# Both cross-attention layers: scores of four head quarters in one go, reciprocal behind the second half's shift, output projection half a sequence later

## The diff under test

Three things move, in both layers alike; no instruction is added or dropped.

- `scores` makes all four quarters of a sequence in one call: four 32-row products, then four masking products; each half's signal follows its second masking product. It waits for the shifts of both halves of the sequence before. It stands behind the first `turn` of the h = 0 slot.
- On VectorE the reciprocal and `cT` go from the head of the h = 1 slot to its end, behind that slot's shift.
- `project_out` goes from the h = 1 slot to the head of the next sequence's h = 0 slot, ahead of `turn` and `scores`; residual add and statistics go to the head of VectorE's h = 0 slot.

```diff
-                def scores(u):
-                    if u.h == 0:
-                        pe.wait_ge(s["q_ready"], u.n + 1)
...
-                    if due(u.k - 1):
-                        pe.wait_ge(s["sub_ready"], u.k - 1)
-                    for e in range(Q2):
-                        rows = slice(32 * (Q2 * u.h + e), 32 * (Q2 * u.h + e) + 32)
-                        mm(ps[u.h][:, e, 0:QK], qT[u.p][rows, :], kd[u.p][rows, :, :], start=True, stop=False)
...
-                    ins.then_inc(s["s_mm"], 1)
+                def scores(b):
+                    pe.wait_ge(s["q_ready"], b.n + 1)
...
+                    if due(2 * b.n):
+                        pe.wait_ge(s["sub_ready"], 2 * b.n)
+                    for q in range(NQ):
+                        rows = slice(32 * q, 32 * q + 32)
+                        mm(ps[q // Q2][:, q % Q2, 0:QK], qT[b.p][rows, :], kd[b.p][rows, :, :], start=True, stop=False)
+                    for q in range(NQ):
+                        rows = slice(0, 128) if full_mask else slice(32 * q, 32 * q + 32)
+                        ins = mm(ps[q // Q2][:, q % Q2, 0:QK], fill[rows, :], bc(out_of[b.p][rows, :], 1, QH),
+                                 start=False, stop=True)
+                        if q % Q2 == Q2 - 1:
+                            ins.then_inc(s["s_mm"], 1)
...
                 def slot(u):                                   # TensorE
                     last = u.seq.plus(-1)
-                    if u.plus(2).real():
-                        scores(u.plus(2))
+                    if u.h == 0 and u.seq.plus(-2).real():
+                        project_out(u.seq.plus(-2))
                     if u.real():
                         turn(u)
                     if u.h == 0:
+                        if u.seq.plus(1).real():
+                            scores(u.seq.plus(1))
                         if u.seq.plus(2).real():
                             project_in(u.seq.plus(2))
                         if last.real():
                             values(last)
                     else:
-                        if last.real():
-                            project_out(last)
                         if u.seq.plus(3).real():
                             turn_x(u.seq.plus(3))
...
                 def slot(u):                                   # VectorE: pieces moved whole
-                    if u.h == 1 and o.real():                  # reciprocal, cT of o = seq - 1
...
+                    if u.h == 0 and v.real():                  # residual add, statistics of v = seq - 2
...
                     if u.h == 0 and n.real():                  # normalised x of seq + 3
...
+                    if a.real():                               # maxima and shift of half u + 2
...
-                    if u.h == 1 and o.real():                  # residual add, statistics of o
...
+                    if u.h == 1 and o.real():                  # reciprocal, cT of o = seq - 1
```

More of the change, by code:

```diff
@@ new lines, in scores @@
+                def scores(b):
+                    pe.wait_ge(s["q_ready"], b.n + 1)
+                    pe.wait_ge(s["kd_ready"], b.n + 1)
+                    pe.wait_ge(s["out_of_ready"], b.n + 1)
+                    if isinstance(b.n, int) and b.n == 0:
+                        pe.wait_ge(s["fill_ready"], 1)
+                    if due(2 * b.n):
[9 more added lines that the diff above has]
+                            ins.then_inc(s["s_mm"], 1)
@@ L1125, in slot @@
                     a = u.plus(2)
-                    m, n, o = u.seq.plus(2), u.seq.plus(3), u.seq.plus(-1)
-                    if u.h == 1 and o.real():
[L1128 to L1153, removed]
+                    m, n, o, v = u.seq.plus(2), u.seq.plus(3), u.seq.plus(-1), u.seq.plus(-2)
@@ new lines, in slot @@
+                    if u.h == 0 and v.real():
+                        i = bass.ds(v.n, 1)
+                        dve.wait_ge(s["o_mm"], v.n + 1)
+                        dve.wait_ge(s["xb_ready"], v.n + 1)
+                        V.tensor_tensor(S.x[:, i, :], S.x[:, i, :], bc(pyo[:, T:2 * T], 1, 1), ALU.add
+                                        ).then_inc(s["x_ready"], 1)
+                        dve.wait_ge(s["x_ready"], v.n + 1)
+                        V.bn_stats(S.bn[:, i, :], S.x[:, i, :]).then_inc(s["stats"], 1)
@@ L1168, in slot @@
                                         ).then_inc(s["out_of_ready"], 1)
-                    if u.h == 1 and o.real():
[L1170 to L1176, removed]
+                    if a.real():
+                        sc = ps[a.h][:, :, 0:QK].rearrange("p e (i k) -> p e i k", k=TC)
+                        dve.wait_ge(s["s_mm"], a.k + 1)
+                        if due(a.k - 3):
+                            dve.wait_ge(s["sub_ready"], a.k - 3)
+                        V.tensor_reduce(top[a.p][a.h][:, :].rearrange("p (e i) -> p e i", i=QH), sc, AX.X, ALU.max
+                                        ).then_inc(s["top_ready"], 1)
@@ new lines, in slot @@
+                    if a.real():
+                        dve.wait_ge(s["top_ready"], a.k + 1)
+                        if due(Q2 * (a.k - 3)):
+                            dve.wait_ge(s["pt_mm"], Q2 * (a.k - 3))
+                        V.tensor_tensor(pr[a.p][a.h][:, :, :].rearrange("p (e i) k -> p e i k", i=QH), sc,
+                                        bc(top[a.p][a.h][:, :].rearrange("p (e i) -> p e i", i=QH), 3, TC),
+                                        ALU.subtract).then_inc(s["sub_ready"], 1)
@@ new lines, in slot @@
+                    if u.h == 1 and o.real():
+                        dve.wait_ge(s["y_mm"], o.n + 1)
+                        if due(o.n):
+                            dve.wait_ge(s["cT_ready"], o.n)
+                        V.reciprocal(rden[:, :], pyo[:, 2 * T:3 * T]).then_inc(s["rden_ready"], 1)
+                        dve.wait_ge(s["rden_ready"], o.n + 1)
+                        if due(o.n):
+                            dve.wait_ge(s["o_mm"], o.n)
+                        if full_mask:
+                            V.tensor_tensor(cT[:, :], rden[:, :], pyo[:, 0:T], ALU.mult).then_inc(s["cT_ready"], 1)
+                        else:
+                            V.scalar_tensor_tensor(cT[:, :], rden[:, :], some[:, bass.ds(o.n, 1)], pyo[:, 0:T],
+                                                   ALU.mult, ALU.mult).then_inc(s["cT_ready"], 1)
```

## The program it belongs to

```python
def _L0_xattn_ref(x, memory, memory_mask, Wq, bq, Wkv, bkv, Wout, bout):
    q = x @ Wq + bq
    k, v = jnp.split(memory @ Wkv + bkv, 2, axis=-1)
    ...
    scores = jnp.einsum('bhqd,bhkd->bhqk', q_h * DK ** (-0.5), k_h)
    mask0 = memory_mask[:, None, :, :] == 0            # one row of 77 for a sequence
    attn = jax.nn.softmax(jnp.where(mask0, -jnp.inf, scores), axis=-1)
    ctx = jnp.einsum('bhqk,bhkd->bhqd', jnp.where(mask0, 0.0, attn), v_h)
    ...
    return ctx @ Wout + bout
def _L1_xattn_ref(Q, K, V, mask, Wq, bq, Wk, bk, Wv, bv, Wo, bo):
    ...                                                # the same, mask of 128 x 77 for a sequence
    return out @ Wo.T + bo
x = x + _L0_xattn_ref(_layernorm(x), ctx_1024, mask_Bx1xS2_if1, ...)
...
x = x + _L1_xattn_ref(_layernorm(x), ctx_1024, ctx_1024, mask_Bx1xSxS2_ik0, ...)
```

## Baseline

| | |
|---|---|
| time, median of 3 (lowest to highest) | 2363.31 us (2358.45 to 2364.55) |
| profiled execution: its own time, span | 2367.75 us, 2365.9 us |
| busy over the span | PE 86%, DVE 78%, ACT 59%, POOL 60% |
| granted TensorE clock, mean | 0.939 |
| first cross layer: writes of `cT` | 32, from 1008.4 to 1213.2 us |
| second cross layer: writes of `cT` | 32, from 1978.5 to 2184.8 us |
| 1140 to 1200 us (first cross layer) | PE busy 59.22, DVE 46.51, ACT 38.26, POOL 17.36 us |
| 1960 to 2020 us (second cross layer and its approach) | PE busy 59.96, DVE 40.39, ACT 35.27, POOL 18.62 us; granted clock 0.87 |

### One profiled run, no edit

How to read it: one execution, slowest core, us unless ns; L and a number is a source line. 1 busy time by engine, 2 the same in 40 slices (tenths; PEclk the granted TensorE clock), 3 DMA queues, 4 the chain that set the end, 5 groups by cost and what they waited for, 6 DMA issues and landing times. The chain is left out here.

```text
span 2365.9 us, 44200 instructions
## 1 busy us (share of the span) xinstructions
PE 2039.7 (86%) x13760; PEld 1276.2 (54%) x13760; DVE 1852.6 (78%) x2871; ACT 1404.9 (59%) x2582; POOL 1429.4 (60%) x1094
## 2 busy tenths in 40 slices
PE   3889888888988887699988795899999989999586
PEld 1334333333433433477765793566666657777486
DVE  4999999999999999477766442888888876777544
ACT  4667666767676765166655462566666655665364
POOL 4788888888888887333237563556666542332656
PEclk7999999999999999699989897899999998999598
DMA  4222222222222222200011331000000001000442
GB/s 123 76 74 74 77 74 74 73 76 75 74 75 75 73 76 76 74 13 12 11 38 58 102 94 31 10 9 9 9 9 9 5 4 58 12 12 6 174 137 67
DMA packets 104422, 130.69 MB, mean 55 GB/s; under 512 B 33668, under 2 KB 65718, under 8 KB 103632
## 3 DMA queue, kind: packets, MB, share of 16 engines
q1 hardware_dynamic: 95600, 111.19, 16.1%
q0 software_dynamic: 8192, 17.59, 2.1%
q10 hardware_dynamic: 512, 0.53, 0.1%
HBM read 111.16 MB, written 25.20 MB: 58 GB/s over the span
## 5 line engine op out<-in xcount | busy, mean ns | idle before, releaser
L830 POOL TENSOR_TENSOR m_hc<-m_h,m_cs 128x1024 f32<-128x1024 f32 x256 | 602.8, 2359 | 166.9 <-DVE m_h L740 161.1
L740 DVE TENSOR_TENSOR_SCAN m_h<-m_da,m_pdb 128x1024 f32<-128x1024 f32 x256 | 585.2, 2286 | 27.5 <-DVE m_pdb L712 3.9
L431 PE MATMUL m_py<-m_hc,ident 128*128 128x512 f32 x1024 | 496.0, 605 | 1.7 <-POOL m_hc L830 1.7
L615 ACT ACTIVATE m_da<-m_dt,m_aneg 128x508 f32<-128x508 f32 x512 | 332.6, 710 | 125.2 <-DVE m_h L740 101.3
L712 DVE TENSOR_TENSOR m_pdb<-m_du,m_pdb 128x1024 f32<-128x1024 f32 x256 | 309.0, 1207 | 11.0 <-POOL m_du L806 9.1
L431 PEld LDWEIGHTS m_py<-m_hc,ident 128*128 128x128 f32 x1024 | 195.0, 193 | 211.7 <-issue 202.7
L1083 ACT ACTIVATE x_prT<-x_pt 77x512 f32<-77x512 f32 x256 | 138.0, 586 | 137.0 <-PE x_pt L985 136.2
L1199 POOL TENSOR_TENSOR x_kd<-x_kT,x_hm 128x308 f32<-128x308 f32 x64 | 45.1, 705 | 279.2 <-ACT x_v_raw L1095 279.2
L420 PE MATMUL m_pdb<-m_bcrow,m_sel 96*128 96x512 bf16 x256 | 100.0, 391 | 126.3 <-DVE m_h L740 125.1
L2078 POOL TENSOR_TENSOR d_r<-d_mean_sq,minus_half 128x20 f32<-128x20 f32 x32 | 113.6, 3549 | 109.0 <-DVE d_mean_sq L2049 109.0
L420 PEld LDWEIGHTS m_pdb<-m_bcrow,m_sel 96*128 96x128 bf16 x256 | 25.1, 98 | 265.2 <-DVE m_h L740 242.6
(11 more groups left out here) (308 smaller groups left out, 4469.4 us busy)
## 6 DMA issues: line engine op xcount, KB each, us to landing
m_cs<-crow SPq DMA_DIRECT2D x256, 256.0 KB, 3.1
f_row<-f_sorted SPq DMA_DIRECT2D x24, 400.0 KB, 4.1
c_row<-c_sorted SPq DMA_DIRECT2D x40, 144.0 KB, 2.3
d_back<-c_routed SPq DMA_DIRECT2D x32, 128.0 KB
f_sorted<-in_F_blank SPq DMA_DIRECT2D x9, 400.0 KB, 6.1
cw_gud<-in_C_gud SPq DMA_DIRECT2D x1, 3456.0 KB
x<-in_x SPq DMA_DIRECT2D x8, 256.0 KB, 4.8
fw_w<-in_F_w SPq DMA_DIRECT2D x1, 2048.0 KB, 8.4
```

The lines of the kernel that those rows point to most:

```text
L431: ins = mm(py[:, c, :], S.ident[:, :], hc[n % BUF][:, c, :], start=n == 0, stop=n == NS - 1)
L615: A_(dst, src, ACT.Exp, scale=aneg[:, d, c, n:n + 1]).then_inc(s["da_ready"], 1)
L740: V.tensor_tensor_scan(h[n % BUF][:, way], da[n % BUF][:, d:d + CH * GT][:, way], pdb[:, b:b + 2, :].rearrange("p c t -> p (c t)")[:, way] ...
L830: P.tensor_tensor(hc[n % BUF][:, :, :], h[n % BUF][:, :].rearrange("p (c t) -> p c t", c=CH), bc(cs[n % BUF][:, :], 1, CH), ALU.mult).then ...
```

## On the chip

The kernel now needs 0.62% more time.

| | before | after |
|---|---|---|
| time, median of 10 | 2362.95 us (nine from 2357.49 to 2369.88, one of 4445.05) | 2376.94 us (2374.66 to 2378.87) |
| ratio of after to before | | 1.0062 (95% interval 1.0050 to 1.0074) |
| profiled execution: its own time, span | 2367.75, 2365.9 us | 2377.12, 2375.3 us |
| PE busy, DVE busy | 86%, 78% | 84%, 78% |
| granted clock, mean | 0.939 | 0.943 |

The kernel became slower, by 14 us where plus 65 was forecast (2376.94 us against 2428, with a range of 2400 to 2450).

The account below looks back on a forecast made before the run. The prediction took a closed loop through VectorE and the projection to replace TensorE as the bound: 1.05 and 1.2 us more over about 30 sequences each, 67 us, less 2 for hand-overs, plus 65: 2428 us, range 2400 to 2450.

Parts of the forecast that it names:

- TensorE was the bound before, 58.98 of 60 us busy: Cross layers before the change: TensorE sets the pace, busy 58.98 of 60 us.
- The new order closes a loop through VectorE and projection: Cross layers: scores wait for turn, behind project_out, which waits for cT, made only behind both shifts of the last scores.
- A turn takes 7.65 and 7.85 us: One turn of the loop, first and second cross layer: 1.05 and 1.2 us more than before.
- TensorE would save 0.3 us a sequence: Scores and masks on TensorE: four quarters estimated at 1.35 us against 1.70, or 0.3 us a sequence.
- The pace before is 6.61 and 6.65 us: Sequence time before: 6.61 us from 31 steps in the first cross layer, 6.65 from the second layer's table row.
- Starts and ends of the layers change nothing: Layer starts and ends: no term given; the sum counted only about 30 sequences in each layer.
- the 67: Both cross layers: 1.05 and 1.2 us more a sequence over about 30 sequences each, 67 us in all.
- 2 us more: Whole sum: 2 us taken off for hand-overs counted twice, leaving plus 65 us.
- The strongest way to the other side: Cross layers: four row groups at once, VectorE overlaps better, TensorE bound about 6.3 us a sequence, 2345 us; faster 0.06.

Follow-up runs that it names:

- both chains cut: Against the changed kernel: project_out moved behind scores on TensorE, residual add and statistics moved behind normalised x and out_of on VectorE; 2341.47 us, ratio to before 0.9897.
- the two moves alone: Changed kernel with scores one half at a time again; reciprocal, cT and project_out stay moved; one run, 2649.77 us against 2361.24 before.

## Afterwards

### Why the direction was right and the size more than four times too large

**Main cause of the outcome.** The change replaced a pace set by TensorE's work by one set by a closed chain: scores of four quarters, maxima and shifts of both halves, reciprocal, `cT`, output projection, transposes, scores of the next sequence. One turn takes 7.10 us in the first cross layer and 7.19 in the second, against a steady 6.78 and 6.82 before. Over the two layers that lost 19.6 us between first and last `cT`; faster starts of the layers gave 7.4 back, as the one profile of each kernel has it. Three runs show the chain and not an engine's work: the projection issued twice, 0.22 us more where TensorE was idle for 1.03, lengthened every period by 0.22 us and the kernel to 2391.6 us; letting VectorE fill its 0.70 us wait for the projection with other work (its residual add moved behind that work) gained nothing that can be measured (2375.9 us against 2376.9); and the projection moved behind the scores, together with that move of the residual add, brought 2341.5 us (steps of 6.24 and 6.52 us in the first layer), 23 us below the kernel before. The projection's move alone gave only 4 us (2373.1 us), since a second chain, over residual add, first half's shift, exponential, copies and transposes, is nearly as long.

**Step by step.** *TensorE was the bound before, 58.98 of 60 us busy*: right; in the first layer VectorE waited 0.8 to 0.9 us in each sequence for TensorE's values. *The new order closes a loop through VectorE and projection*: right, piece by piece, and TensorE fell to 50.68 us busy. *A turn takes 7.65 and 7.85 us*: this is the step that failed, too long by 0.55 and 0.66. Most of it is one mis-sized term, the scores of four quarters until the first maxima, put at 1.5 us (1.7 in the second layer, which was put 0.2 us above the first); they took 1.05 and 1.30. I had read two quarters' 0.63 us from the first product to the masks as a cost for each quarter that repeats, with an overlap at the seams only. The trace after shows all eight product instructions within 0.80 us, where four took 0.79: the four row groups work at the same time. That agrees with the Trainium skill, "TensorE: Matmul & The Clock Gate", section "Measured speedup vs the span model", by which row tiles of 32 rows run together and each adds only a few nanoseconds to the span (3.07 times faster for four at 512 columns): two more quarters added 0.01 us here. The rest lay in smaller pieces: maxima and shifts 3.28 us and not 3.4, `cT` to projection 0.06 and not 0.15, and in the second layer a shorter `cT` (0.29 us against 0.35); the transposes took 0.12 more than the 0.85 put for them.

*TensorE would save 0.3 us a sequence*: it saved about 0.85 in the first layer, four quarters in the 0.86 us that two had taken, and 0.72 in the second (1.28 us for four, 1.00 for two). It lies in TensorE's idle time here; with both chains cut, 0.40 and 0.26 us a sequence of it show in the steps.

*The pace before is 6.61 and 6.65 us*: 31 steps' mean, and so wrong for the steady part. It held the last steps of 5.86, 5.24 and 4.37 us, while 26 steps of the pipeline read 6.78 in the mean (7.01 and 6.55 by turns in the first layer). A steady turn of the new chain was set against a mean with the short last steps in it, which made the baseline 0.17 us a sequence too good. The steady pace itself isn't even: one sequence in two carries a gap in TensorE's stream. From the timeline of the kernel before, the same place in two sequences running:

```profile
1131.11 0.27 PE L1023 MATMUL x_pqkv<-ident,x_xh 128*128 128x128 f32 x1
1131.63 0.79 PE L1000 MATMUL x_ps<-x_kd,x_qT 32*128 32x308 f32 x4 [0.25 <-issue]
...
1138.07 0.27 PE L1023 MATMUL x_pqkv<-ident,x_xh 128*128 128x128 f32 x1
1138.27 0.79 PE L1000 MATMUL x_ps<-x_kd,x_qT 32*128 32x308 f32 x4
```

0.52 us from one to the next, then 0.20. The loop holds two sequences a pass, so this is most likely the price of a pass (argued, not tested); an engine bound by its own work pays it, and one that waits for a chain anyway hides it: the changed kernel's steps are 7.10 us throughout.

*Starts and ends of the layers change nothing*: left out of the sum, and they gave back 7.4 us. From the first maxima to the first `cT` the first layer took 22.8 us before and 18.9 after, the second 19.9 and 16.6. TensorE's clock is low through this time: from 990 to 1002 us it was 0.50 in the kernel before and 0.65 in the changed one. At half the clock a pair of quarters took 1.40 us for its products and four together 1.41, so half of that cost fell away. It is the scores' part of the change that shortens the starts: with it alone they took 16.0 and 16.2 us, with the two moves alone 26.0 and 21.3. In the first layer 1.1 us of the gain is a transfer that landed earlier (TensorE waited for `ctxT`, the attended input, until 9.2 us behind the first maxima before, 8.1 after), and the kernels with the residual add moved and with the projection issued twice, which differ from the changed one only behind the first `cT`, took 16.9 and 19.6 us, so the 7.4 us is good to about 3.

**The sum again, with what was measured**: 30 steps of the two layers with periods corrected by 0.55 + 0.66 and baselines by 0.17 + 0.17 take 46 us from the 67; the starts take 7, and 14 are left. That this meets the measured difference of the medians is in part luck: the forecast had taken off 2 us more, and between the two profiles, where the starts and steps were read, the difference is 9.4 us, of which minus 2.8 has no account. The strongest way to the other side was told as TensorE running all four row groups at once, with its own work of 6.3 us a sequence as the bound and 2345 us as the time. Its first condition came true, but the chain of 7.1 us stood above it; its numbers come close to the kernel with both chains cut (6.24 to 6.58 us, 2341.5 us).

**What stays open**: with the scores' part alone the kernel took 2370.6 us (1.0024 of before), with all three 2376.9 us (1.0062): 6 us by the medians, 9 by the ratios. The steady steps differ by 0.13 us in the first layer and 0.06 in the second, 5 us over 26 steps each; the starts of the layers differ by 3.3 us between the two profiles (16.0 and 16.2 us against 18.9 and 16.6), which is no more than they vary, so what of the rest is real wasn't resolved. Nor was the price of a pass of TensorE's loop tried by itself.

### What to carry to other kernels

When a change makes a buffer's next fill wait for all of its readers, write down the closed chain from fill to fill across the engines and compare its length with the bound engine's work a period: the longer one is the pace, and here 0.85 us of TensorE's time saved turned into idle time. Cutting one chain is worth no more than the distance to the next one (4 us and 1 us alone, 35 together), so cut both before judging either. Take the steady period from the steps in the middle of a layer and not from first to last, and price small row-group products as a group.

### What the runs showed of the hardware

- Score products of 32 rows for four quarters took 0.80 us, for two 0.79, both with 308 columns of f32; at half the clock 1.41 and 1.40. Masking products that span all 128 rows don't share the array in this way. Four of 32 rows held TensorE 0.24 us (1126.35 to 1126.59 after the change) and two 0.22 (1125.34 to 1125.56 before); four of 128 rows held it 0.54 us (2052.07 to 2052.61) and two 0.28, as these lines of the kernel before show. So the first maxima come 1.30 us behind the first product in the second layer instead of 1.05.

```profile
2041.69 0.44 PE L1004 MATMUL x_ps<-x_out_of,x_fill 128*128 128x308 bf16 x2
...
2041.97 1.04 PE L985 MATMUL x_pt<-ident,x_pr 128*77 128x128 f32 x8
```

- TensorE kept a granted clock of 1.00 through a whole layer with a wait of 1.04 us in each 7.10. In the kernel with the two moves and without the four-quarter scores, which was run once, the clock fell to 0.73 in the mean with waits of 2.11 us for `cT`. The same transposes took 1.99 instead of 1.10 us, and the kernel lost 289 us where the longer chain alone was put at 125; in a step of 10.59 us the lower clock made up 1.6. The Trainium skill, "TensorE: Matmul & The Clock Gate", section "What's actually happening", states that a gate sets the clock by how busy TensorE has been of late. The traces agree so far that the kernel with the longer waits is the one whose clock fell; the busy time doesn't show it, 50.68 us in 60 at the full clock in one kernel against 50.41 at a mean of 0.73 in the other, since the lower clock stretches the busy time.
